# A transformer sandwich on eight cores: the convolved values of the first attention turned into token tiles by transposing DMAs

**Profile.** How to read it: one execution, slowest core, us unless ns; L and a number is a source line. 1 busy time by engine, 2 the same in 40 slices (tenths; PEclk the granted TensorE clock), 3 DMA queues, 4 the chain that set the end, 5 groups by cost and what they waited for, 6 DMA issues and landing times.

```text
span 2223.2 us, 34385 instructions; the slowest of 8 cores (2208.5 to 2223.2 us)
## 1 busy us (share of the span) xinstructions
PE 2063.1 (93%) x11906; PEld 1041.4 (47%) x11906; DVE 1098.6 (49%) x1825; ACT 787.2 (35%) x1175; POOL 319.2 (14%) x723
## 2 busy tenths in 40 slices
PE   5998798999999997599998989999999999999996
PEld 2544354444444442366654544444444444444442
DVE  4465866666666656677766842222222222222256
ACT  3457763432333335355525961111111111111122
POOL 3200422100000014633311110000000000000023
PEclk9999999999999998699999999999999999999998
DMA  9447854522222238510107004222121212121034
GB/s 222 64 156 210 289 171 145 130 77 67 67 77 76 79 36 157 91 39 30 40 20 115 2 7 71 39 38 41 36 42 34 45 32 47 30 48 29 38 114 152
DMA packets 91371, 177.94 MB, mean 80 GB/s; under 512 B 31644, under 2 KB 36804, under 8 KB 91204
## 3 DMA queue, kind: packets, MB, share of 16 engines
q0 software_dynamic: 57248, 66.67, 17.2%
q1 hardware_dynamic: 33956, 109.08, 15.5%
HBM read 199.88 MB, written 25.17 MB: 101 GB/s over the span
## 4 chain that ended last, share of the span: by engine, by line
PE 80%; DVE 6%; issue 5%; ACT 3%; DMA 3%; POOL 2%; DVEq 0%; POOLq 0%; ACTq 0%; SPq 0%
PE ps_m L1081 19%; PE ps_h L707 10%; PE ps_i5a L996 10%; PE ps_i5b L996 10%; PE ps_y L737 9%; PE ps_pj L762 6%; PE ps_o L624 2%; PE ps_qkv L470 2%; PE ps_s L598 2%; DMA wv_b<-L_attn_W_qkv 2%; PE ps_w L665 1%; PE ps_qkv L500 1%; PE ps_qkv L518 1%; ACT q_fm L1851 1%; PE ps_om L980 1%
## 5 line engine op out<-in xcount | busy, mean ns | idle before, releaser
L1544 DVE SCALAR_TENSOR_TENSOR X<-ps_m,rw_tm,X 128x512 f32<-128x512 f32 x256 | 192.1, 750 | 630.6 <-PE ps_m L1081 627.9
L1081 PE MATMUL ps_m<-w2b,hm 128*128 128x512 bf16 x2048 | 450.2, 381 | 1.5 <-DVE X L1544 1.5
L1081 PEld LDWEIGHTS ps_m<-w2b,hm 128*128 128x128 bf16 x2048 | 200.5, 98 | 245.9 <-issue 11.3
L1819 ACT ACTIVATE hm<-ps_i5a 128x1024 bf16<-128x1024 f32 x64 | 65.5, 1024 | 538.4 <-PE ps_i5a L996 538.4
L737 PE MATMUL ps_y<-w2c,hf 128*128 128x512 bf16 x1024 | 232.0, 384 | 10.5 <-DVE X L1319 10.5
L996 PE MATMUL ps_i5a<-q_fm,w1b 128*128 128x512 bf16 x1024 | 234.7, 383 | 1.6 <-ACT hm L1819 1.6
L707 PE MATMUL ps_h<-q_fm,w1c 128*128 128x512 bf16 x1024 | 234.8, 381 | 1.4 <-ACT w1c L1672 1.4
L996 PE MATMUL ps_i5b<-q_fm,w1b 128*128 128x512 bf16 x1024 | 231.7, 379 | 0.0
L1319 DVE TENSOR_TENSOR X<-X,ps_y 128x512 f32<-128x512 f32 x224 | 152.8, 687 | 135.3 <-PE ps_y L737 135.1
L762 PE MATMUL ps_pj<-wqkv,n1b 128*128 128x384 bf16 x1024 | 183.2, 327 | 7.7 <-DVE v_tm L1346 5.1
L1706 ACT ACTIVATE hf<-ps_h,b_pp 128x512 bf16<-128x512 f32 x128 | 87.4, 688 | 285.2 <-PE ps_h L707 285.1
(11 more groups left out here) (332 smaller groups left out, 2400.7 us busy)
## 6 DMA issues: line engine op xcount, KB each, us to landing
wabs<-L_ffn_W SPq DMA_DIRECT2D x64, 512.0 KB, 5.3
tw<-L_ffn_W SPq DMA_DIRECT2D x64, 512.0 KB, 3.7
w1b<-L_ffn_w POOLq DMA_DIRECT2D x8, 2048.0 KB, 15.2
w2b<-L_ffn_w POOLq DMA_DIRECT2D x8, 2048.0 KB, 14.7
xs<-L_attn_x SPq DMA_DIRECT2D x8, 1024.0 KB, 11.4
xin<-L_attn_x POOLq DMA_DIRECT2D x16, 512.0 KB, 6.9
x_sc<-xin POOLq DMA_DIRECT2D x16, 512.0 KB, 6.1
xr<-x_sc SPq DMA_DIRECT2D x16, 512.0 KB, 5.7
```

The source lines that it names most:

```text
L1081: ins = t.matmul(ps_m5[k % 4][:], hm[n % 2][:, ic * 512 + u * 128:ic * 512 + (u + 1) * 128], w2b[:, o + ic * 1024 + half * 512:o + ic * 10 ...
L1544: v.scalar_tensor_tensor(dd, ps_m5[k % 4][:], rw2_tm[:, i * 8 + e:i * 8 + e + 1], dd, ALU.mult, ALU.add).then_inc(s_mev, 1)
L1819: s.activation(hm[n % 2][:, ipr * 1024:(ipr + 1) * 1024], ps_i5[ipr % 2][:], AF.Gelu).then_inc(s_mg, 1)
```

**Old kernel.**

- time, median of three runs: 2225.59 us
- profiled execution, slowest core: 2223.2 us
- TensorE (PE) busy: 2063.1 us, 93%
- VectorE (DVE) busy: 1098.6 us, 49%
- ScalarE (ACT) busy: 787.2 us, 35%
- share of the chain that ended last: PE / DVE / DMA: 80% / 6% / 3%
- queue of the sync engine: 33956 packets, 109.08 MB, 15.5% of 16 engines' span
- granted TensorE clock, mean of each die: 0.980 and 0.978

**Computes.**

```python
qkv = x @ W_qkv + b_qkv
q, k, v = jnp.split(qkv, 3, axis=-1)
A = jax.nn.softmax(jnp.where(mask, q @ k.T / np.sqrt(d), -jnp.inf), axis=-1)
w0, w1, w2 = (W_vconv[:, 0], W_vconv[:, 1], W_vconv[:, 2])
C = w0 * v_prev + w1 * v + w2 * v_next      # v shifted by one token either way
out = A @ C - diagA[:, None] * (w2 * v_next)
```

**Modification.** TensorE's transposes and the DVE's copies are taken out. After each convolution the sync engine issues two transposing DMAs, from `cfm` to `C_tm` and from `dfm` to `D_tm`, each for a whole tile of 128 x 2048, in the same queue as the weight loads, ahead of loads 2, 5, 9, 13, 17, 21, 25 and 29. A convolution that reuses a buffer pair waits for the DMAs that read it, and the first A @ C waits for all sixteen. Some semaphores are merged or replaced by others, without another order of work.

```diff
-        def conv_transposes(fc, q):                  # TensorE
-            d = 4 * fc + q
-            if q == 0:
-                t.wait_ge(s_cb, fc + 1)
...
-            for j in range(8):
-                ins = t.transpose(ps_ct[d % 2][:, j * 128:(j + 1) * 128],
-                                  src[:, (q % 2) * 1024 + j * 128:(q % 2) * 1024 + (j + 1) * 128], idbf[:])
...
                 q_group(fc, tg)
-                if fc < 7:
-                    conv_transposes(fc + 1, tg)
...
+            if i == 0:                               # TensorE, attend
+                for k in range(2):
+                    t.wait_ge(s_cvl[k], 128)
...
-        def conv_evict(fc):                          # VectorE
-            for q in range(4):
...
-                v.tensor_copy(tile_view(C_tm if q < 2 else D_tm, fc, q % 2),
-                              ps_ct[d % 2][:].rearrange("p (j c) -> p j c", j=8)).then_inc(s_cev, 1)
...
             if fc > 1:
-                v.wait_ge(s_ct, 12 + 4 * fc)
+                v.wait_ge(s_cvl[fc % 2], 32 * (fc // 2))
...
+    CONV_AT = (2, 5, 9, 13, 17, 21, 25, 29)
...
+        def conv_transposes(fc):                     # sync engine
+            q.wait_ge(s_cb, fc + 1)
+            if fc == 0:
+                q.wait_ge(s_ct, 16)
+                q.wait_ge(s_wqe, 4)
+            q.dma_start(out=tile_view(C_tm, fc), in_=cfm[fc % 2][:], transpose=True).then_inc(s_cvl[fc % 2], 16)
+            q.dma_start(out=tile_view(D_tm, fc), in_=dfm[fc % 2][:], transpose=True).then_inc(s_cvl[fc % 2], 16)
+
         for k in range(64):
+            if k in (CONV_AT):
+                conv_transposes(CONV_AT.index(k))
             abs_load(k)
```

More of the change, by code:

```diff
@@ L287, in build @@
     s_dvc, s_acc, s_poc = sem("dve_chain"), sem("act_chain"), sem("pool_chain")
-    s_gid, s_vconst, s_bql, s_bq, s_wv = (sem("ident_made"), sem("consts_made"), sem("qkv_bias_loaded"),
-                                          sem("qk_bias_made"), sem("vconv_loaded"))
+    s_gid, s_vconst, s_bql, s_bq = sem("ident_made"), sem("consts_made"), sem("qkv_bias_loaded"), sem("qk_bias_made")
     s_bt = sem("qkv_bias_pe")
     s_x = [sem("x_loaded%d" % k) for k in range(4)]
-    X_FIRST = 32
+    XR_FIRST, X3_FIRST = 32, (160, 160, 32, 32)
     s_u = [sem("ffn_w_loaded%d" % k) for k in range(NSLOT1)]
@@ L302, in build @@
     s_qp, s_qev = sem("qkv_psum"), sem("qkv_evicted")
-    s_cb, s_ct, s_cev = sem("conv_made"), sem("conv_transposed"), sem("conv_evicted")
+    s_cb, s_ct, s_cev = sem("conv_made"), sem("weights_transposed"), sem("weights_evicted")
+    s_cvl = [sem("conv_landed%d" % k) for k in range(2)]
     s_sps, s_max, s_exp = sem("score_psum"), sem("score_max"), sem("score_exp")
@@ L313, in build @@
     s_yvar, s_yr, s_x2y = [sem(n) for n in ("y_var", "y_rstd", "x2_made")]
-    s_xr = [sem("x1_loaded%d" % k) for k in range(2)]
     s_kl, s_kc = sem("k_loaded"), sem("k_consts")
@@ L317, in build @@
     s_bl, s_su, s_sue = sem("basis_loaded"), sem("setup_psum"), sem("setup_evicted")
-    s_bs, s_m3, s_r3, s_ap3, s_t3, s_e3, s_p, s_pe, s_pd = [
-        sem(n) for n in ("bn_half_stats", "ln3_stats", "ln3_rstd", "ln3_applied", "n3_transposed", "n3_ready",
+    s_m3, s_r3, s_ap3, s_t3, s_e3, s_p, s_pe, s_pd = [
+        sem(n) for n in ("ln3_stats", "ln3_rstd", "ln3_applied", "n3_transposed", "n3_ready",
                          "p_psum", "p_ready", "p_decayed")]
@@ L325, in build @@
         sem(n) for n in ("st_psum", "st_ready", "r_psum", "r_ready", "l1out_psum", "l1out_stats", "l1out_rstd",
-                         "x3_made", "x3_stored")]
+                         "x3_made", "rows_stored")]
     s_m5, s_r5, s_ap5, s_t5, s_e5, s_ng, s_nge, s_gr, s_gx, s_gy, s_rw = [
@@ L339, in build @@
     s_mi, s_mg, s_mm, s_mev = [sem(n) for n in ("moe_i_psum", "moe_gelu", "moe_m_psum", "moe_added")]
-    s_mF, s_rF, s_xbF, s_oF, s_out = [
-        sem(n) for n in ("out_stats", "out_rstd", "x3_shifted", "out_made", "out_stored")]
+    s_mF, s_rF, s_xbF, s_oF = [
+        sem(n) for n in ("out_stats", "out_rstd", "x3_shifted", "out_made")]
     nblk = [(128 * (i + 1) + 511) // 512 for i in range(NT)]
@@ L353, in mrow, with tile_view @@
         return mqk[kc // 4], (kc % 4) * 1024
-    def tile_view(tl, fc, half):
-        return bass.AP(tl, half * 8 * D + fc * 128, [[NT * D, 128], [D, 8], [1, 128]])
+    def tile_view(tl, fc):
+        return bass.AP(tl, fc * 128, [[NT * D, 128], [D, NT], [1, 128]])
     def fm_view(tl, i):
@@ L520, in q_group @@
             ins.then_inc(s_qp, 1)
-        def conv_transposes(fc, q):
-            d = 4 * fc + q
-            if q == 0:
-                t.wait_ge(s_cb, fc + 1)
[L526 to L530, removed]
-            for j in range(8):
-                ins = t.transpose(ps_ct[d % 2][:, j * 128:(j + 1) * 128],
-                                  src[:, (q % 2) * 1024 + j * 128:(q % 2) * 1024 + (j + 1) * 128], idbf[:])
-            ins.then_inc(s_ct, 1)
         t.wait_ge(s_gid, 2)
@@ L556, in tensor_program @@
                 qk_weight_transposes(12 + a)
-            if a in (4, 5):
-                conv_transposes(0, 2 * (a - 4))
-                conv_transposes(0, 2 * (a - 4) + 1)
         t.wait_ge(s_kd, 2)
@@ L619, in attend @@
             t.wait_ge(s_atev, cgrp[i + 1])
-            if i > 0:
+            if i == 0:
+                for k in range(2):
+                    t.wait_ge(s_cvl[k], 128)
+            else:
                 t.wait_ge(s_oev, i)
@@ L630, in tensor_program @@
         t.wait_ge(s_qev, 80)
-        t.wait_ge(s_cev, 44)
         for it in range(NT + 1):
@@ L1096, in vector_program @@
         ch = Chain(v, s_dvc)
-        nbs = [0]
         def half_stats(src, u):
@@ L1101, in half_stats @@
                 ins = v.bn_stats(bst[:, 12 * u + 6 * half:12 * u + 6 * half + 6], src[:, half * 512:(half + 1) * 512])
-            ins.then_inc(s_bs, 1)
-            nbs[0] += 1
-            v.wait_ge(s_bs, nbs[0])
+            ch.link(ins)
         v.memset(ones_f[:], 1.0)
@@ L1144, in vector_program @@
             weight_evict(c)
-        def conv_evict(fc):
-            for q in range(4):
-                d = 4 * fc + q
-                v.wait_ge(s_ct, 16 + d + 1)
-                v.tensor_copy(tile_view(C_tm if q < 2 else D_tm, fc, q % 2),
-                              ps_ct[d % 2][:].rearrange("p (j c) -> p j c", j=8)).then_inc(s_cev, 1)
-        v.wait_ge(s_wv, 16)
+        v.wait_ge(s_kl, 176)
         v.wait_ge(s_app, 16)
@@ L1168, in vector_program @@
                                    cf[:, 0:T - 1], ALU.mult, ALU.add).then_inc(s_cb, 1)
-            if fc > 0:
-                conv_evict(fc - 1)
             if fc == 0:
@@ L1175, in vector_program @@
             if fc == 0:
-                v.wait_ge(s_kl, 160)
+                v.wait_ge(s_kl, 176)
                 v.wait_ge(s_kc, 1)
@@ L1200, in vector_program @@
                 v.tensor_tensor(kpow[:, 0:128], kpow[:, 0:128], gm01[:], ALU.mult).then_inc(s_kd, 1)
-        conv_evict(7)
         def diagonal(i):
@@ L1242, in vector_program @@
             if i >= 0:
+                if i == 0:
+                    for k in range(2):
+                        v.wait_ge(s_cvl[k], 128)
                 v.wait_ge(s_o, i + 1)
@@ L1284, in x2_make @@
             v.wait_ge(s_yr, y_var_no(x))
-            v.wait_ge(s_xr[x % 2], 16 * (x // 2 + 1))
+            v.wait_ge(s_x[x % 2], XR_FIRST + 16 * (x // 2 + 1))
             v.scalar_tensor_tensor(xrow(i), xrow(i), rY[:, i:i + 1], xr[x % 2][:],
@@ L1598, in scalar_program @@
                     n_apply(4 * tg + 4 + (0, 1, 3, 4).index(fc))
-        s.wait_ge(s_kl, 160)
+        s.wait_ge(s_kl, 176)
         s.activation(scl[0:1, 2:3], scl[0:1, 0:1], AF.Sigmoid)
@@ L1859, in x3_shift @@
         def x3_shift(i):
-            s.wait_ge(s_x[i % 4], X_FIRST + 16 * (i // 4 + 1))
+            s.wait_ge(s_x[i % 4], X3_FIRST[i % 4] + 16 * (i // 4 + 1))
             s.wait_ge(s_rF, i + 1)
@@ L1911, in gpsimd_program @@
         g.dma_start(out=wv_pp[:].rearrange("p (c k) -> p c k", k=3),
-                    in_=inp["L0_attn_W_vconv"].rearrange("(c p) k -> p c k", p=128)).then_inc(s_wv, 16)
+                    in_=inp["L0_attn_W_vconv"].rearrange("(c p) k -> p c k", p=128)).then_inc(s_kl, 16)
         g.dma_start(out=scl[0:1, 0:1], in_=inp["L1_attn_decay_logit"]).then_inc(s_kl, 16)
@@ L1940, in gpsimd_program @@
         g.wait_ge(s_qp, 80)
-        g.wait_ge(s_ct, 48)
+        g.wait_ge(s_cvl[0], 128)
+        g.wait_ge(s_cvl[1], 128)
         xin_load(2)
@@ L2200, in sync_program @@
                 q.wait_ge(s_x2y, x - 1)
-            q.dma_start(out=xr[x % 2][:], in_=x1_sc[i * 128:(i + 1) * 128, :]).then_inc(s_xr[x % 2], 16)
+            q.dma_start(out=xr[x % 2][:], in_=x1_sc[i * 128:(i + 1) * 128, :]).then_inc(s_x[x % 2], 16)
         for p in range(NT):
@@ L2210, in sync_program @@
                 q.wait_ge(s_oF, i - 3)
```

(4 more changed lines are left out.)

**Forecast.** The prediction took DVE copies to bound the query-product blocks before and DMA engines after: 6 us more over eight blocks plus some 2 us for late first loads gave 2234 us, range 2208 to 2266.

**After the run.** The kernel now needs 0.71% more time.

The changed kernel takes 2240.3 us where the kernel before takes about 2224.4 us by the ratio of their executions: the ratio is 1.0071, 95% interval 1.0057 to 1.0084, so it is 0.7% slower, about 15.8 us.

What follows compares the result with a forecast made beforehand.

Steps and rivals of the forecast that it cites:

- What bounded the stage before was the pause for the DVE's copies, 10.8 us a block, and the removal frees it.: Query products of the first attention, 136 to 220 us: TensorE waits for DVE copies; 22 us of DVE work removed.
- Freed, a block is paced by the DMA engines, through which loads and transposes go.: Query-product blocks: TensorE at 6.9 us, ScalarE or the DMA engines would pace them; weight loads alone 6.4 us a block.
- A transposing DMA takes about 2.6 us, since its pieces are small.: Each 512 KB transposing DMA beside the weight loads: estimated slower than a plain load, 2.6 against 1.6 us.
- A block takes 11.6 us, 0.8 more than before, 6 us over eight.: Each query-product block: four weight loads, 6.4 us, plus two transposing DMAs make 11.6 us; eight blocks lose 6 us.
- Loads that land later behind the transposes add some 2 us.: Start of the query-product stage: in the in-order queue the first weight loads land later behind transposes, some 2 us more.
- If transposes ran at the rate of a plain load, 2215 us.: Strongest opposing case: transpose 1.6 us, block 9.6 us, TensorE's first 1.8 us gone too; 2215 us. Chance of faster 0.30.

**Why the direction was right and the size too small.**

Main cause: the stage in which the convolved values are moved is limited by the DMA engines once TensorE and the DVE are relieved, and the sixteen transposing DMAs go in packets of 256 bytes, in which these engines move 213 GB/s instead of the 400 of long rows. With plain copies in 256-byte rows in place of the transposes the kernel took 2237.6 us, near the 2240.3 us of the transposes; with the same bytes in 4 KB rows it took 2215.7 us. The parts, each run beside the kernel before and put on its 2224.4 us:

| kernel | ratio to before | us against before |
|---|---|---|
| transposes gone from TensorE and DVE, nothing in their place | 0.9929 | -15.8 |
| plain copies of the same bytes, long rows | 0.9969 | -6.9 |
| plain copies of the same bytes, 256-byte rows | 1.0075 | +16.7 |
| the change: transposing DMAs | 1.0071 | +15.8 |

The removal is worth some 16 us and the transposing DMAs cost 32. Of the eight pairs, one for each block of 128 features, seven fall into the stretch filled by loads, at 2 x 2.46 us each: 34 us, near the 32 measured. This is no law: by the same count the copies in long rows, 1.31 us each at 400 GB/s, would cost 18 us, and they cost 9.

Packet size is most of it and not all. Averaged over the eight cores, the kernel took 2232.5 us with the transposes, 2226.9 us with copies in 256-byte rows and 2207.2 us with long rows: of 25 us between the transposes and the long rows some 20 come with the small packets. The other 5 or 6 belong to the transposing itself or to its longer issue, which no run separates.

The points of the prediction:

- *What bounded the stage before was the pause for the DVE's copies, 10.8 us a block, and the removal frees it.* Right: with nothing in its place the removal gives 15.8 us, and the first A @ C on core 2 starts at 198.1 instead of 214.2 us. No run takes out the DVE's copies or TensorE's transposes alone.
- *Freed, a block is paced by the DMA engines, through which loads and transposes go.* Right: on core 2 their share from 145 to 208 us rose from 0.66 to 1.07, and ScalarE's waits for weight loads from 2.1 to 39.4 us between 125 and 235 us. Four loads at 1.6 us (512 KB at 330 GB/s, from 304 GB/s at a share of 0.92 in the kernel before) and two transposes at 2.46 us make 11.3 us; the blocks measured 11.35 us.
- *A transposing DMA takes about 2.6 us, since its pieces are small.* Right in mechanism and near in size: 2.46 us alone, from 213 GB/s. That the pieces are the main reason was a guess then; copies in 256-byte rows at 217 GB/s show it. Two statements of the Trainium skill differ from these numbers. The Trainium skill, "Advanced Engine Details and Errata", X-Bar Transpose (TRN2), puts transposes at the speed of regular DMAs, 350 to 400 GB/s; here that holds only against copies in rows of the same 256 bytes. The Trainium skill, "DMA: Bandwidth & Descriptors", Why small descriptors are slow (HBM only), says that transfers between SBUF and SBUF do not suffer from small pieces; here they lost nearly half their rate, 217 against about 400 GB/s, and the measurement decides.
- *A block takes 11.6 us, 0.8 more than before, 6 us over eight.* Near in size: between the sync engine's transposes a block took 11.35 us, where the copies of C on core 2 before, at 146.50 and four blocks on at 189.05 us, were 10.64 apart. That the total fits is partly luck, as the blocks are not alike: five blocks in the middle lost 6.6 us (57.8 against 51.3), and the last one hardly any.
- *Loads that land later behind the transposes add some 2 us.* This is the term that was mis-sized. The first two blocks took 26.5 us on core 2 where they took 19.0 before, 7.5 us more (7.9 averaged over cores 0 to 3). The load that ScalarE needed next was issued only when the second pair had been, from 135.31 to 144.72 us, and it landed at 148.96 us. Here too the packets count more than the order: on the average of cores 0 to 3, the two blocks took 19.3 us before, 21.0 with plain copies in the same places of the queue, 25.8 with copies in 256-byte rows and 27.1 with the transposes. The end adds only 0.9 us.
- *If transposes ran at the rate of a plain load, 2215 us.* Plain copies of the same bytes gave 2215.7 us. That the number fits is luck: it was worked out from 9.6 us a block, and the blocks took 8.0, as loads and copies together moved 374 GB/s and not 330; the start took back part of that gain.

A rival that is weakened: that the sync engine, held for over 8 us of each block by issuing transposes, kept the loads back. With the loads issued by GpSimd ScalarE waited longer for them and the time rose to 2275.7 us, though that run also changed the loads' kind of queue. The copies in 256-byte rows say more: the first two were issued in 1.87 us together and still moved at 217 GB/s. But a block's two copies still hold the queue for some 6 us beside loads, so the queue's share in the loss is not measured by itself.

Nor is it TensorE's clock, granted at 0.89 in that stretch after and 1.00 before, a mean of its two levels (1.2 and 2.4 GHz): TensorE was busy 42 of 63 us, with pauses while it waited for ScalarE, and ScalarE, which waited 19.6 us for query products on core 2 before, waits for none after. The chain of work that ended last runs through the sync engine's queue and the loads.

**What to carry to other kernels.**

Before work moves from an engine to the DMA engines, ask what share they will have in that stage once the engine is free, not what share they have now: here 0.66 became 0.94 by the removal alone. Price a DMA by the packets it goes in: the first transfer that runs with nothing beside it gives the rate. Count the start of the stage by itself: a load that stands behind the first of the new transfers is late once, by more than an average block shows, here 7.5 us.

**What the runs showed that was not expected.**

- Plain copies with long rows mix well with loads: both together moved 374 GB/s from 145 to 208 us on core 2, where the loads alone, with the transposes left out, moved 284 GB/s at a share of 0.94. A full share at one rate does not mean that the engines have nothing left for transfers of another kind, so the share alone does not prove a limit.
- The issue of one transposing DMA took from 2 to 15 us, by what else was in flight; such a length in the sync engine's timeline is not a fixed cost of the instruction.
- Two queues did worse than one: transposes and loads in the sync engine's queue moved 280 GB/s from 145 to 208 us on core 2, and 199 GB/s with the loads in GpSimd's queue, at shares of 1.07 and 1.16. Whether the second queue or its kind does it is open.
- While GpSimd filled two tiles of 128 x 16384 in bf16, 13.8 us each, one multiplication on the DVE took 23.29 us instead of 0.75, and two longer DVE steps beside them took their usual 2.35 us.
